# The last product of the expert units with the matrix standing and the rows moving

**Profile.** How to read it: one execution, slowest core, us unless ns; L and a number is a source line. 1 busy time by engine, 2 the same in 40 slices (tenths; PEclk the granted TensorE clock), 3 DMA queues, 4 the chain that set the end, 5 groups by cost and what they waited for, 6 DMA issues and landing times.

```text
span 995.2 us, 14823 instructions
## 1 busy us (share of the span) xinstructions
PE 983.6 (99%) x5555; PEld 865.6 (87%) x5555; DVE 540.2 (54%) x1023; ACT 367.1 (37%) x595; POOL 387.0 (39%) x408
## 2 busy tenths in 40 slices
PE   9999999999999999999999999999999998999998
PEld 4488888889998888998989899998989897888898
DVE  5466675656646564444544554554545544555554
ACT  5534434344334343333333333333333342333332
POOL 0033243443453027735270826446170707523230
PEclk9999999999999999999999999999999999999999
DMA  9567778778733024442424345353423311322220
GB/s 354 155 209 241 238 213 259 248 223 248 228 143 111 1 69 144 140 99 59 117 80 91 121 129 172 94 174 80 107 81 74 112 38 40 100 63 64 64 65 33
DMA packets 109241, 131.38 MB, mean 132 GB/s; under 512 B 66320, under 2 KB 83984, under 8 KB 109168
## 3 DMA queue, kind: packets, MB, share of 16 engines
q1 hardware_dynamic: 98752, 99.60, 35.0%
q0 software_dynamic: 10416, 30.81, 8.7%
HBM read 92.11 MB, written 38.27 MB: 131 GB/s over the span
## 4 chain that ended last, share of the span: by engine, by line
PE 94%; DVE 3%; POOL 1%; ACT 1%; issue 1%; DMA 0%; POOLq 0%; DVEq 0%; ACTq 0%
PE bank L1394 44%; PE bank L1420 23%; PE bank L1304 18%; PE bank L1297 4%; PE bank L1323 2%; DVE adj_l L900 1%; DVE zx_l L909 1%; POOL W L613 1%; PE bank L1339 1%; PE bank L1355 1%; PE bank L1354 1%; PE bank L1362 0%; POOL W L611 0%; ACT zx_h L731 0%; DVE g L1174 0%
## 5 line engine op out<-in xcount | busy, mean ns | idle before, releaser
L1394 PE MATMUL bank<-xTc_h,W 128*128 128x512 f32 (+2 forms) x1488 | 457.2, 369 | 0.0
L1394 PEld LDWEIGHTS bank<-xTc_h,W 128*128 128x128 f32 x1488 | 276.4, 189 | 34.0
L1394 PE MATMUL bank<-xTc_l,W 128*128 128x512 f32 (+2 forms) x744 | 273.9, 368 | 0.0
L1174 DVE TENSOR_TENSOR g<-bank,sil 128x512 f32<-128x512 f32 (+2 forms) x186 | 116.4, 626 | 245.2 <-ACT sil L808 245.1
L1420 PE MATMUL bank<-W,gT_h 128*128 128x256 f32 x1302 | 243.2, 284 | 3.4 <-DVE gT_l L1187 3.4
L1420 PEld LDWEIGHTS bank<-W,gT_h 128*128 128x128 f32 x1302 | 210.9, 190 | 16.3 <-DVE gT_l L1187 7.5
L808 ACT ACTIVATE sil<-bank 128x512 f32<-128x512 f32 (+2 forms) x186 | 101.6, 546 | 324.9 <-PE bank L1394 324.9
L1304 PE MATMUL bank<-adj_h,xn_hl 128*128 128x512 f32 (+1 forms) x624 | 187.6, 375 | 3.2 <-DVE adj_l L900 3.2
L1420 PE MATMUL bank<-W,gT_l 128*128 128x256 f32 x651 | 183.9, 282 | 0.0
L1187 DVE TENSOR_TENSOR gT_l<-g,gT_h 128x512 fp32r<-128x512 f32 (+2 forms) x185 | 129.4, 700 | 82.0 <-ACT gT_h L814 82.0
L814 ACT ACTIVATE gT_h<-g 128x512 fp32r<-128x512 f32 (+2 forms) x185 | 107.6, 582 | 135.7 <-DVE g L1174 134.5
(11 more groups left out here) (118 smaller groups left out, 630.1 us busy)
## 6 DMA issues: line engine op xcount, KB each, us to landing
adj_raw<-adj_in SPq DMA_DIRECT2D x65, 512.0 KB, 4.3
raw_w<-experts_in SPq DMA_DIRECT2D x30, 768.0 KB, 4.4
adj_raw<-adj_in SPq DMA_DIRECT2D x26, 384.0 KB, 4.0
sorted_dram<-zrow POOLq DMA_DIRECT2D x54, 128.0 KB, 4.1
sorted_dram<-zrow POOLq DMA_DIRECT2D x20, 256.0 KB, 4.6
xt<-sorted_dram SPq DMA_DIRECT2D x64, 64.0 KB, 2.4
y_dram<-y_ring SPq DMA_DIRECT2D x8, 512.0 KB, 3.2
xt<-sorted_dram SPq DMA_DIRECT2D x64, 48.0 KB, 4.1
```

The source lines that it names most:

```text
L1174: dve.tensor_tensor(g[b][:, 0:n * P], bank[2 * b + 1][:, 0:n * P], sil[b][:, 0:n * P], ALU.mult).then_inc(s_chunk_product, 1)
L1394: mm = pe.matmul(dst[:, 0:n * P], w, moving, start=(k == 0), stop=(k == 3 * DC - 1))
```

**Timings so far.**

| | before |
|---|---|
| median of 3 runs | 996.7 us (996.21 to 997.08) |
| the profiled execution's own time | 996.98 us |
| its span | 995.2 us |
| granted TensorE clock | 1.00 |
| busy: TensorE / its weight loads | 983.6 us (99%) / 865.6 us (87%) |
| busy: VectorE / ScalarE / GpSimd | 540.2 us (54%) / 367.1 us (37%) / 387.0 us (39%) |
| chain of waits, share of TensorE | 94% |
| DMA packets, of them under 512 bytes | 109,241, 66,320 |
| loads of units' rows from `sorted_dram`, pieces of 128 bytes | 64 of 64 KB, median 2.4 us to landing; 64 of 48 KB, 4.1 us |
| stores of four-tile units to `y_dram` | 8 of 512 KB, median 3.2 us to landing |

**Computes.**

```python
x = x + (adj @ (layernorm(x) @ weight) + bias)
h = layernorm(x)
scores = softmax(h @ gate_w.T); topk_w, topk_i = top_k(scores, 2)      # 8 experts
for i in range(8):
    y += comb[:, i:i+1] * ((silu(h @ w1[i].T) * (h @ w3[i].T)) @ w2[i].T)   # hidden 768
x = x + y + (silu(h @ sw1.T) * (h @ sw3.T)) @ sw2.T                    # shared, hidden 1536
```

**Patch.** For units of more than one tile, the last matrix stands in TensorE and the rows move, up to 512 columns at a time, so that the result comes out with features on the partitions. It gathers in banks 4 and 5 for even units and 6 and 7 for odd ones. VectorE transposes squares of 32 from PSUM into `y_ring`, behind the next job's first low part and no longer ahead of it; eight DMAs a unit store it in pieces of 128 bytes. `chunk_down` of a unit waits for the emptying of the unit before the last.

```diff
+def turned_out(i):
+    return routed(i) and tiles(i) > 1
+def stores(u):
+    return DC * P // SQ if turned_out(ROUTED + u) else 1
+def stored(b, end):
+    return 16 * sum(stores(v) for v in range(b, end, 2))
...
+        def unit_bank(i, c):
+            return bank[4 + 2 * ((i - ROUTED) % 2) + c]
...
                 sp.wait_ge(s_chunk_added, i + 1)
+                if turned_out(i):
+                    for k in range(P // SQ):
+                        rows_of = y_dram[slot * P:(slot + n) * P, :].rearrange("(s r) (c k f) -> k r c s f", r=SQ, c=DC, f=SQ)
+                        y = y_ring[u % 2][k * SQ:(k + 1) * SQ, 0:n * D].rearrange("r (c s f) -> r c s f", c=DC, f=SQ)
+                        for c in range(DC):
+                            sp.dma_start(rows_of[k, :, c], y[:, c]).then_inc(s_y_out[u % 2], 16)
+                    return
...
-                    at_least(dve, s_y_out[u % 2], 16 * (u // 2))
+                    at_least(dve, s_y_out[u % 2], stored(u % 2, u))
...
+                if turned_out(i):
+                    for c in range(DC):
+                        added = dve.transpose(y_ring[u % 2][:, c * n * P:(c + 1) * n * P], unit_bank(i, c)[:, 0:n * P])
+                    added.then_inc(s_chunk_added, 1)
+                    return
...
-                    if m == 0 and i not in (0, HALF_2):
+                    if m == 0 and i not in (0, HALF_2) and not turned_out(i - 1):
                         chunk_y(i - 1)
...
             def behind(i, m):
+                if m == 0 and turned_out(i - 1):
+                    chunk_y(i - 1)
...
                 if m == 0:
-                    at_least(pe, s_chunk_added, i)
+                    at_least(pe, s_chunk_added, i - 1 if routed(i) and i > ROUTED else i)
...
+                if turned_out(i):
+                    high, low = (x[m % 2][:, 0:n * P] for x in (gT_h, gT_l))
+                    for c in range(DC):
+                        at = last_at(m) + c * P
+                        w_h, w_l = into[:, at:at + P], into[:, at + WCOLS:at + WCOLS + P]
+                        for t, (w, a) in enumerate(((w_h, high), (w_l, high), (w_h, low))):
+                            mm = pe.matmul(unit_bank(i, c)[:, 0:n * P], w, a, start=(m == 0 and t == 0),
+                                           stop=(m == HC - 1 and t == 2), skip_group_check=True)
+                    mm.then_inc(s_chunk_down, 1)
+                    return
```

More of the change, by code:

```diff
@@ L680, in _ @@
             for b in range(2):
-                pool.wait_ge(s_y_out[b], 16 * sum(u % 2 == b for u in range(UNITS)))
+                pool.wait_ge(s_y_out[b], stored(b, UNITS))
             pool.wait_ge(s_y_emptied, 16 * 3)
@@ L1262, in _ @@
             with dve.If(more > 1):
-                dve.wait_ge(s_y_out[0], 16 * (UNITS // 2 + 1))
+                dve.wait_ge(s_y_out[0], stored(0, UNITS))
                 with dve.Fori(1, OVER) as s:
```

**Effect.** Change in run time: -0.34%.

| | before | after |
|---|---|---|
| median of 8 runs | 996.97 us (996.21 to 997.87) | 993.74 us (993.24 to 994.18) |
| ratio after / before | | 0.9966, 95% interval 0.9955 to 0.9977 |
| span of the profiled execution | 995.2 us | 991.9 us |
| matmuls | 5,555 | 5,123 |

What follows compares the result with a forecast made beforehand. TensorE was taken to bound the kernel where the change acts. The sum was 996.7 - 2 (width) - 2 (unit starts) + 0.5 (stores) = 993.2 us; both gains being upper readings, 994.0 us was likeliest, range 990.0 to 998.0.

Steps and rivals of the forecast that it cites:

- TensorE bounds the stretch, so only its own work or a new wait counts.: Where the change acts, TensorE is 99% busy at full clock, others about half; only its work or new waits matter.
- The last product goes almost by columns, so width saves little: 3.3 us at most, taken as 2.: Last product of four-tile and three-tile units: fewer, wider matmuls cost almost by columns, 2 us gain taken of 3.3.
- its two halves: Last product: 1.9 us gained over 48 four-tile steps, 1.4 us over 48 three-tile steps.
- VectorE's new order and the second pair of banks free TensorE at the start of each unit, 2 us.: Unit starts: low part ahead of the emptying, and no wait for the emptying; 2 us gained of TensorE's 3.2 waiting.
- Turning costs VectorE little more than copying.: VectorE's emptying of units: turning 1,024 columns takes 1.24 us against 1.01 us for two copies of 512.
- The small stores hold the gathers back, 0.5 us lost.: Stores of 57,344 pieces of 128 bytes: only the last is pressing, since the gathers wait for it; 0.5 us lost.
- the strongest way to a slower end: Second half's start: small stores delay gathers 6 us, VectorE's wait reaches TensorE, about 999 us; chance of slower overall 0.15.

**Why the time came out at 993.7 us.**

The main cause is the width of the last product's matmuls. With six matmuls of 512 columns in place of twelve of 256, a step of a four-tile unit takes 4.18 us where it took 4.235. With everything else of the change kept and the rows of four-tile units moved in pieces of 256 columns again, the kernel took 996.3 us, against 993.7. A pair of units (one of four tiles and one of three; there are eight pairs) then took 44.50 us, against 44.21 in the changed kernel and 44.60 in the one before. So 0.29 us a pair, 2.3 us in all, is the four-tile units' width. Another 0.02 to 0.03 us is the order and the banks, measured both ways (old order put back on the changed kernel: 44.23 us; new order alone on the kernel before: 44.57 us). The remaining 0.07 us fits the three-tile units, whose step fell from 3.178 to 3.165 us, six times a pair; whether width or orientation did that was not separated.

The prediction's 994.0 us lay 0.3 us from the measured time, and luck had a part in it. Its three terms were 2 us gained by the width, 2 us gained at the starts of units and 0.5 us lost by the stores; measured, they are about 2.9, 0.2 and nothing. The errors largely cancelled: 3.5 us of gain added up, less 0.5, against 3.1 us found in the pairs. Step by step:

- **TensorE bounds the stretch, so only its own work or a new wait counts.** Right. The eight pairs account for 3.1 of 3.2 us, and no new wait came.
- **The last product goes almost by columns, so width saves little: 3.3 us at most, taken as 2.** The mechanism was right and the term too small: the width is worth about (0.29 + 0.07) x 8 = 2.9 us. The working had 40 ns for a step of a four-tile unit and 30 ns for one of a three-tile unit; the steps fell by 55 and 13 ns, so its two halves were off in opposite ways. It then took 2 of its 3.3 us because the starts it read were rounded, and still called this gain an upper reading. The new 512-column matmuls cost 1.38 us for six (230 ns each), slightly less than the 233 ns read from the up-products.
- **VectorE's new order and the second pair of banks free TensorE at the start of each unit, 2 us.** This step failed; the part is worth 0.2 us. Two readings were wrong. TensorE's 3.2 us of idle time behind VectorE's low parts (the low half of each product `g`) were spread over all unit starts, though the list of waits has them as two events, 1.46 us in the single-tile unit and 1.72 us in the second half, and after the change they are 1.49 and 1.72 us. What a unit's start did cost is smaller: its first `chunk_down` took 0.10 us longer than a normal one before and 0.11 us longer after. And the late low part was put down to the copy ahead of it. The copy was not the cause: with nothing ahead of it the low part took 1.63 us and ended at 504.70 us. What it stood behind was GpSimd, whose subtraction in the split of the next weights ran from 502.87 for 1.29 us, to 504.16; the low part ended 0.54 us later. In the kernel before, the same two ended at 504.55 and 505.10 us, 0.55 us apart (GpSimd's row, from its timeline, is below). With the split started one product later, the low part took 0.69 us and the kernel 992.0 us.

```profile
503.26 1.29 POOL L613 TENSOR_TENSOR W<-raw_w,W 128x512 fp32r<-128x512 f32 x1
```

- **Turning costs VectorE little more than copying.** Right, and nearer than the prediction had it: 692 ns for 512 columns out of PSUM, where a copy took 685 ns, and 1.31 us for two, where two copies took 1.28 us in the kernel before with the new order alone. The prediction set 1.24 us for 1,024 columns turned against 1.01 us for "two copies of 512"; those 1.01 us were the emptying of a three-tile unit, one copy of 512 columns and one of 256, which the timeline shows as one row.
- **The small stores hold the gathers back, 0.5 us lost.** Nothing was lost. With one plain store for each unit the kernel took 993.4 us, a pair stayed at 44.20 us, and VectorE's waits for the first gathers were 3.6 us against 3.7. The last unit's store was taken to gate the gathers. In the changed kernel it was issued at 824.20 us, and the gathers began only when GpSimd had ended its last split, near 833.6 us (the two rows are from GpSimd's timeline).

```profile
832.35 1.29 POOL L640 TENSOR_TENSOR W<-raw_w,W 128x512 fp32r<-128x512 f32 x1
834.17 1.09 POOL L714 DMA_INDIRECT gathered<-y_dram,pos  x1 [0.53 <-issue]
```

The path itself is real: behind that wait for the gathers VectorE's next low part is late, and TensorE waits its 1.72 us, in both kernels. In the changed one, from VectorE's timeline and then TensorE's:

```profile
837.04 0.49 DVE L1188 SCALAR_TENSOR_TENSOR x_all<-gathered,w,x_all 128x256 f32<-128x256 f32 x1 [2.85 <-DMA gathered<-y_dram,pos]
...
840.15 0.69 DVE L1219 TENSOR_TENSOR gT_l<-g,gT_h 128x512 fp32r<-128x512 f32 x1 [0.70 <-ACT gT_h L841]
```

```profile
840.90 0.50 PE L1465 MATMUL bank<-W,gT_h 128*128 128x256 f32 x2 [1.72 <-DVE gT_l L1219]
```

But this path starts at GpSimd's split and not at the stores: in the four kernels where it was read (before, changed, plain store, split later) the first gather began 0.53 to 0.54 us after the end of the last split, which lay anywhere from 831.9 to 836.9 us. So the strongest way to a slower end that the prediction named, stores late by 6 us, had little to act on. The last store took 2.0 us to landing; by an estimate from these figures it would have landed at 824.20 + 2.0 + 6 = 832.2 us even then, ahead of the first gather at 834.17 us. That delay itself was not tried.

**What to carry to other kernels.**

Where TensorE is full, count matmuls as well as columns: six of 512 columns replaced twelve of 256 and saved about 55 ns a step (4.18 us against 4.235), about 3 us over the kernel together with the three-tile units, though not one column was saved. Before an idle total in a group of rows is spread over repeated events, look in the list of waits at how many events it is made of. And when an instruction lasts longer in one place than in others of the same shape (1.63 against 0.69 us), look at what the neighbouring engine runs in that moment before you reorder the engine's own work.

**What the runs showed of the hardware.**

VectorE's low part, with two operands in SBUF, did not run side by side with GpSimd's two-operand subtraction. Where it started while the subtraction ran, it ended 0.54 to 0.55 us after the subtraction's end: at 505.10 behind 504.55 us in the kernel before, at 504.70 behind 504.16 us in the changed one. The lost time is in the low part's own duration and not in the idle time ahead of it, so no list of waits shows it. The Trainium skill says it in "SBUF — State Buffer", section "Who interferes with whom": a VectorE instruction with two SBUF inputs contends with a GpSimd instruction that reads SBUF, and the pair of ports that they share is an exclusive lock. The traces agree: 1.51, 1.63 and 1.65 us beside the split, 0.69 us away from it.

The cost of a matmul inside a full stream was 119 to 120 ns for 256 columns and 230 to 233 ns for 512. The isolated gap in the Trainium skill, "TensorE: Matmul & The Clock Gate", section "Back-to-back issue gap", is 2.5 ns above the columns' time at the full clock. An estimate by that page gives 6 x 2.5 = 15 ns saved a step for six matmuls fewer; the runs have 55 ns, and the measurement decides.

59,136 more packets of under 512 bytes (125,456 in the changed kernel, 66,320 in the same kernel with the plain store) left the time of a pair of units unchanged, 44.21 against 44.20 us. The DMA engines were busy for 0.53 of their time from 520 to 620 us, where it was 0.46 with the plain store and 0.44 in the kernel before:

```profile
520.00:620.00 100.00, 100.00 (x494) 89.09 (x493) 51.56 (x74) 33.66 (x58) 43.20 (x40) 1.00 0.53 126
```

That is a row of the changed kernel's stretches; the last three columns are granted clock, DMA share and GB/s.

TensorE's clock fell once in three of the profiled executions, in pieces of 256 columns, new order alone and split later, and not in the others. With the split later, from the stretches of 816 to 824 us:

```profile
816.00:818.00 2.00, 0.92 (x9) 0.78 (x7) 1.87 (x3) 0.73 (x4) 0.00 (x0) 1.00 0.00 0
818.00:820.00 2.00, 1.59 (x5) 1.47 (x6) 0.85 (x4) 0.31 (x1) 0.62 (x1) 0.57 0.00 0
820.00:822.00 2.00, 2.00 (x7) 1.52 (x6) 0.00 (x0) 0.00 (x0) 1.86 (x2) 0.58 0.00 0
822.00:824.00 2.00, 2.00 (x12) 1.68 (x11) 0.24 (x1) 0.60 (x1) 1.90 (x3) 1.00 0.04 8
```

TensorE had just waited 1.50 us for a low part, and then ran at 1.2 GHz for most of 4 us (granted clock 0.57 and 0.58, the mean of stretches with both levels). In the changed kernel it waited 1.49 us at the same place and the granted clock stayed at 1.00; what decided between the two stays open. The fall cost nothing that the times show. VectorE's next wait, for the gathers, was shorter, 1.6 us at the longest where it was 2.9, and TensorE's wait of 1.72 us behind it was gone. The one execution with the split later whose mean clock was 1.000 took 991.97 us, and the three at 0.998 took 991.95, 992.08 and 992.40 us.
